# Scan, feed-forward and both norms of layer 0 as one pipeline over blocks of 512 tokens

**Profiler page.** How to read it: one execution, slowest core, us unless ns; L and a number is a source line. 1 busy time by engine, 2 the same in 40 slices (tenths; PEclk the granted TensorE clock), 3 DMA queues, 4 the chain that set the end, 5 groups by cost and what they waited for, 6 DMA issues and landing times. The chain is left out here.

```text
span 2616.3 us, 52637 instructions
## 1 busy us (share of the span) xinstructions
PE 1986.0 (76%) x20743; PEld 1083.8 (41%) x20760; DVE 1296.8 (50%) x2158; ACT 863.1 (33%) x1315; POOL 630.4 (24%) x396
## 2 busy tenths in 40 slices
PE   4888877789999999985777776377689872988810
PEld 1333332234444444432334444266455451678810
DVE  4888889701110011124777777267455437434434
ACT  3555555322222222235644442011133340212213
POOL 4888888700000000000000000011123200710055
PEclk7999999899999999997988897589888865999955
DMA  5555555400000000000344335356312020169922
GB/s 200 185 190 172 187 186 188 149 33 0 0 0 0 0 0 0 0 1 14 82 115 99 83 84 147 62 177 216 73 22 24 1 98 24 50 197 279 287 71 79
DMA packets 263070, 247.02 MB, mean 94 GB/s; under 512 B 146639, under 2 KB 215312, under 8 KB 262800
## 3 DMA queue, kind: packets, MB, share of 16 engines
q1 hardware_dynamic: 242818, 225.93, 29.3%
q0 software_dynamic: 5632, 12.59, 1.5%
q10 hardware_dynamic: 14478, 6.50, 0.9%
HBM read 181.01 MB, written 55.57 MB: 90 GB/s over the span
## 5 line engine op out<-in xcount | busy, mean ns | idle before, releaser
L408 POOL TENSOR_TENSOR read<-state,crow 128x1024 f32<-128x1024 f32 x128 | 300.7, 2353 | 70.5 <-DVE state L446 70.4
L691 DVE SCALAR_TENSOR_TENSOR X<-p_out,scales,X 128x512 f32 (+1 forms) x16 | 12.0, 750 | 492.6 <-PE p_out L637 492.6
L210 PE MATMUL p_y<-read,centre 128*128 128x512 f32 x512 | 250.7, 607 | 2.3 <-DVE inject L431 1.0
L629 PE MATMUL p_hid<-act,h 128*128 128x512 f32 x512 | 221.6, 593 | 7.5 <-DVE act L685 7.5
L321 ACT ACTIVATE decay<-dt,negA 128x512 f32<-128x512 f32 x256 | 175.3, 687 | 143.6 <-DVE state L446 143.3
L629 PE MATMUL p_hid<-gate,h 128*128 128x512 f32 x512 | 221.0, 592 | 0.0
L446 DVE TENSOR_TENSOR_SCAN state<-decay,state,inject 128x512 f32<-128x512 f32 x128 | 163.2, 1275 | 5.8
L1056 POOL MEMSET V<- 128x256 f32 x1 | 0.3, 312 | 682.0 <-POOLq L475 682.0
L446 DVE TENSOR_TENSOR_SCAN state<-decay,inject 128x512 f32<-128x512 f32 x128 | 154.5, 1207 | 0.5 <-ACT decay L321 0.4
L629 PEld LDWEIGHTS p_hid<-act,h 128*128 128x128 f32 x512 | 96.6, 190 | 132.5 <-issue 130.8
L199 PE MATMUL p_row<-parts,select 128*128 128x512 bf16 x164 | 70.5, 430 | 104.1 <-DVE inject L431 103.8
(11 more groups left out here) (266 smaller groups left out, 3661.5 us busy)
## 6 DMA issues: line engine op xcount, KB each, us to landing
crow<-row_scratch SPq DMA_DIRECT2D x128, 512.0 KB, 3.8
wts<-in_experts SPq DMA_DIRECT2D x96, 384.0 KB, 4.2
scan_in<-record_scratch SPq DMA_DIRECT2D x32, 768.0 KB, 4.3
brow<-row_scratch SPq DMA_DIRECT2D x40, 512.0 KB, 5.0
record_scratch<-rec SPq DMA_DIRECT2D x8, 2560.0 KB, 12.3
slot_scratch<-zeros SPq DMA_DIRECT2D x12, 512.0 KB, 4.8
xin<-slot_scratch SPq DMA_DIRECT2D x96, 64.0 KB, 4.0
result_scratch<-ys ACTq DMA_DIRECT2D x96, 64.0 KB, 3.9
```

What stands on the lines that cost most here:

```text
L210: mm = nc.tensor.matmul(p_y[:, h, :], centre[:, :], read[:, k % READS, half[h]], start=False, stop=(n == NSTATE - 1))
L408: nc.gpsimd.tensor_tensor(read[:, k % READS, :], state[:, k % STATES, :], crow[:, k % CROWS, :], ALU.mult).then_inc(s_read, 1)
L629: mm = nc.tensor.matmul(p_hid[:, i % 4, :], wt[:, k, m * 128:(m + 1) * 128], src[:, h, k, :], start=(k == 0), stop=(k == KT - 1))
```

**Starting point.**

- median of 3 executions: 2623.22 us (2616.1 to 2624.17)
- the profiled execution: 2618.07 us, span of its trace 2616.3 us
- TensorE, VectorE, ScalarE, GpSimd busy: 1986.0, 1296.8, 863.1, 630.4 us
- scan with first norm: from 0 to about 517 us
- feed-forward: from about 527 to about 1147 us
- second norm: to about 1191 us
- layer 1: from there to the end

**Computes.**

```python
def _L0_attn_ref(x, W_xproj, W_dt, b_dt, A_log):
    xp = x @ W_xproj                       # 16 of B, 16 of C, 64 of rank
    Bm, Cm = xp[..., :16], xp[..., 16:32]
    dt = jax.nn.softplus(xp[..., 32:] @ W_dt + b_dt)
    A_bar = jnp.exp(-jnp.exp(A_log) * dt[:, :, None, :])
    Bu = Bm[:, :, :, None] * dt[:, :, None, :] * x[:, :, None, :]
    # h[t] = A_bar[t] * h[t-1] + Bu[t], along the 1024 tokens
    return jnp.einsum('bsn,sbnd->bsd', Cm, h_all)

def _L0_ffn_ref(x, ...):
    h = jax.nn.silu(_tlin(x, w1_w, w1_s)) * _tlin(x, w2_w, w2_s)   # 128 -> 512
    h = jax.nn.gelu(_tlin(h, h1_w, h1_s), approximate=False)       # 512 -> 512
    h = jax.nn.gelu(_tlin(h, h2_w, h2_s), approximate=False)       # 512 -> 512
    return _tlin(h, w3_w, w3_s)                                    # 512 -> 128

x = _layernorm(x + _L0_attn_ref(x, ...))
x = _layernorm(x + _L0_ffn_ref(x, ...))
```

**Patch.** The three stages become one loop over 16 blocks of 512 tokens. In step i the engines work on the feed-forward of block i, the scan of block i+1 and the projections of block i+2. All injections are now on GpSimd, from one transfer per state that spreads the rows of B and C together. The decay lies in SBUF. The last state of a block's first half is kept in `carry`. VectorE adds the reads of two states before TensorE sums them, 8 products per block in place of 16. The centring of the second norm is folded into w3 and a product with the centring matrix. The functions for layer 1 stay, but the gathers of the last stage are issued without a wait per group, on one semaphore per group, and a table of ScalarE is asked for ahead of that stage. The diff, cut to its core; the functions that it replaces stand above.

```diff
-POOL_STATES = (3, 6, 9, 12, 15)
-CROWS, BROWS = 4, 2
-INJECTS, STATES, DECAYS, READS = 4, 3, 3, 8
-WEIGHTS = 8
+INJECTS, STATES, READS, PAIRS, ROWS = 4, 4, 4, 4, 6
+EARLY = 12
...
+            def rows_out(j):
+                sp.wait_ge(s_bcf, j + 1)
+                sp.dma_start(rows[j], bcf[DTR:DTR + 2 * N, j % 2, :]).then_inc(s_rows, 16)
+
+            def row_in(k):
+                j, n = k // N, k % N
+                sp.wait_ge(s_rows, 16 * (j + 1))
+                if k >= ROWS:
+                    sp.wait_ge(s_read, k - ROWS + 1)
+                both = rows[j].rearrange("(g n) t -> n g t", n=N)[n:n + 1]
+                sp.dma_start(brow[:, k % ROWS, :, :], both.broadcast_to([D, 2, T])).then_inc(s_brow[k % ROWS], 16)
+            for k in range(NB * N):
+                if k % N == 13 and real(k // N + 1):
+                    rows_out(k // N + 1)
+                row_in(k)
...
+            def projected(q):
+                if q:
+                    pe.wait_ge(s_dt, q)
+                if q == HALVES:
+                    pe.wait_ge(s_x1, 16)
+                if q == 2 * HALVES:
+                    pe.wait_ge(s_xrest, 16)
+                nc.tensor.matmul(p_in[0:DTR + 2 * N, :], wproj[:, :], tokens(q), start=True, stop=True).then_inc(s_proj, 1)
+
+            def step_size(q):
+                pe.wait_ge(s_bcf, q + 1)
+                pe.wait_ge(s_low, q + 1)
+                nc.tensor.matmul(p_in[:, :], wdt[:, :], low[:, :], start=True, stop=True).then_inc(s_z, 1)
+
+            def centred_x(j):
+                if j:
+                    pe.wait_ge(s_y1, j)
+                nc.tensor.matmul(p_y[:, :], centre[:, :], tokens(j), start=True, stop=False)
+
+            def summed(j, p):
+                g = SUMS * j + p
+                pe.wait_ge(s_pair, g + 1)
+                nc.tensor.matmul(p_y[:, :], centre[:, :], pair[:, g % PAIRS, :], start=False,
+                                 stop=(p == SUMS - 1)).then_inc(s_sum, 1)
+
+            def variance1(j):
+                pe.wait_ge(s_sq1, j + 1)
+                if j >= 2:
+                    pe.wait_ge(s_log2, j - 1)
+                nc.tensor.matmul(p_var[:, :], mean_w[:, :], square[:, 0, :], start=True, stop=True).then_inc(s_var1, 1)
+
+            def variance2(i):
+                pe.wait_ge(s_sq2, i + 1)
+                pe.wait_ge(s_log1, min(i + 2, NB))
+                nc.tensor.matmul(p_var[:, :], mean_w[:, :], square[:, 1, :], start=True, stop=True).then_inc(s_var2, 1)
+
+            def gate_up(i, m):
+                bank = 2 * (m % 2)
+                if m == 0:
+                    pe.wait_ge(s_y1, i + 1)
+                if m >= 2:
+                    pe.wait_ge(s_gate, KT * i + m - 1)
+                elif i:
+                    pe.wait_ge(s_act2, KT * (i - 1) + bank + 1)
+                nc.tensor.matmul(p_hid[:, bank, :], w1[:, m * 128:(m + 1) * 128], tokens(i), start=True, stop=True).then_inc(s_g, 1)
+                if m >= 2:
+                    pe.wait_ge(s_prod, KT * i + m - 1)
+                elif i:
+                    pe.wait_ge(s_act2, KT * (i - 1) + bank + 2)
+                nc.tensor.matmul(p_hid[:, bank + 1, :], w2[:, m * 128:(m + 1) * 128], tokens(i), start=True, stop=True
+                                 ).then_inc(s_u, 1)
+
+            def hidden1(i, m):
+                if m % 2:
+                    pe.wait_ge(s_prod, KT * i + 3 + m // 2)
+                else:
+                    pe.wait_ge(s_gate, KT * i + 3 + m // 2)
+                for k in range(KT):
+                    if m == 0:
+                        pe.wait_ge(s_prod, KT * i + k + 1)
+                    mm = nc.tensor.matmul(p_hid[:, m, :], h1[:, k, m * 128:(m + 1) * 128], act0[:, k, :],
+                                          start=(k == 0), stop=(k == KT - 1))
+                mm.then_inc(s_mm1, 1)
+
+            def hidden2(i, m, part):
+                for k in part:
+                    if k == 0:
+                        pe.wait_ge(s_act1, KT * i + m + 1)
+                    if m == 0:
+                        pe.wait_ge(s_act1, KT * i + k + 1)
+                    mm = nc.tensor.matmul(p_hid[:, m, :], h2[:, k, m * 128:(m + 1) * 128], gate[:, k, :],
+                                          start=(k == 0), stop=(k == KT - 1))
+                if part[-1] == KT - 1:
+                    mm.then_inc(s_mm2, 1)
+
+            def output(i):
+                if i:
+                    pe.wait_ge(s_y2, i)
+                nc.tensor.matmul(p_out[:, :], centre[:, :], tokens(i), start=True, stop=False)
+                for k in range(KT):
+                    pe.wait_ge(s_act2, KT * i + k + 1)
+                    mm = nc.tensor.matmul(p_out[:, :], w3c[:, k, :], act0[:, k, :], start=False, stop=(k == KT - 1))
+                mm.then_inc(s_mm3, 1)
+
+            def folded():
+                pe.wait_ge(s_f, 16 * 6)
+                pe.wait_ge(s_sc, 1)
+                for k in range(KT):
+                    mm = nc.tensor.matmul(p_hid[:, k, 0:D], w3[:, k * 128:(k + 1) * 128], scaled_centre[:, :], start=True, stop=True)
...
+            for i in range(-2, NB + 1):
+                f, c, q = real(i), real(i + 1), real(i + 2)
+                if c:
+                    summed(i + 1, 1)
+                if f:
+                    gate_up(i, 0)
+                if q:
+                    projected(i + 2)
+                if f:
+                    gate_up(i, 1)
+                if real(i - 1):
+                    variance2(i - 1)
+                if c:
+                    summed(i + 1, 2)
+                if f:
+                    gate_up(i, 2)
+                    gate_up(i, 3)
+                if q:
+                    step_size(i + 2)
+                if i == -1:
+                    folded()
+                if i == 0:
+                    pe.wait_ge(s_folded, KT)
+                for m in range(KT):
+                    if f:
+                        hidden1(i, m)
+                    if c and m < 3:
+                        summed(i + 1, 3 + m)
+                for m in range(KT):
+                    if f:
+                        hidden2(i, m, (0, 1))
+                    if c and m == 2:
+                        variance1(i + 1)
+                    if f:
+                        hidden2(i, m, (2, 3))
+                    if c and m < 2:
+                        summed(i + 1, 6 + m)
+                if f:
+                    output(i)
+                if q:
+                    centred_x(i + 2)
+                    summed(i + 2, 0)
...
+            def decayed(j, n):
+                act.wait_ge(s_dt, j + 1)
+                if j:
+                    act.wait_ge(s_state, N * (j - 1) + n + 1)
+                nc.scalar.activation(decay[:, n, :], dt[:, j % 2, :], ACT.Exp, scale=negA[:, n:n + 1]).then_inc(s_decay, 1)
...
+            for i in range(-2, NB + 1):
+                f, c, q = real(i), real(i + 1), real(i + 2)
+                if real(i - 1):
+                    squared2(i - 1)
+                if f:
+                    gated(i, 0)
+                if q:
+                    rows_kept(i + 2)
+                    rank_kept(i + 2)
+                if f:
+                    for m in range(1, KT):
+                        gated(i, m)
+                    nc.scalar.preload_act_table_set(LN_EXP)
+                if q:
+                    softened(i + 2)
+                if i == -2:
+                    act.wait_ge(s_a, 1)
+                if real(i - 1):
+                    factor2(i - 1)
+                if c:
+                    for n in range(EARLY, N):
+                        decayed(i + 1, n)
+                if i == -1:
+                    act.wait_ge(s_fold, 1)
+                    for k in range(KT):
+                        nc.scalar.copy(w3c[:, k, :], p_hid[:, k, 0:D]).then_inc(s_folded, 1)
+                if f:
+                    for m in range(KT):
+                        gelu1(i, m)
+                    if c:
+                        nc.scalar.preload_act_table_set(LN_EXP)
+                if q:
+                    for n in range(EARLY - 4):
+                        decayed(i + 2, n)
+                if c:
+                    squared1(i + 1)
+                if q:
+                    for n in range(EARLY - 4, EARLY - 2):
+                        decayed(i + 2, n)
+                if c:
+                    factor1(i + 1)
+                if q:
+                    for n in range(EARLY - 2, EARLY):
+                        decayed(i + 2, n)
+                if f:
+                    for m in range(KT):
+                        gelu2(i, m)
+                    if not c:
+                        nc.scalar.preload_act_table_set(LN_EXP)
...
+            def dt_times_x(j):
+                pool.wait_ge(s_dt, j + 1)
+                if j >= 2:
+                    pool.wait_ge(s_inj, N * (j - 1))
+                nc.gpsimd.tensor_tensor(dtx[:, j % 2, :], dt[:, j % 2, :], tokens(j), ALU.mult).then_inc(s_dtx, 1)
```

(104 more changed lines are left out.)

**Predicted.** TensorE was to bound layer 0's joined loop: 70 + 797 - 13 + 32 + 5 = 891 us against 1191, saving 300. With 17 us from gathers, 2623 - 300 - 17 = 2306, stated as 2315 us for added waits, between 2260 and 2385.

**Effect.** New time over old: 0.927, so faster.

| | before | after |
|---|---|---|
| median | 2621.91 us | 2430.9 us (2423.8 to 2432.78, 4 executions) |
| ratio | | 0.927 (95% interval 0.9245 to 0.9294) |
| span of the profiled execution | 2616.3 us | 2427.5 us |
| layer 0 done, first transfer of layer 1 issued | 1194.05 us | 1022.48 us |
| first gather of the last stage issued | 2497.58 us | 2325.36 us |

The kernel is faster, by 189 us between the two spans where some 310 were forecast. Layer 0 gave 171.6 us of them (1194.05 - 1022.48), the gathers 14.3 us (99.96 us from the first to the last issued, then 85.66). The rest, 2.9 us, is small change in layer 1 and in the tail. The gathers gave nearly the 17 us that were forecast; the shortfall lies in layer 0, where 300 us were.

A forecast was written before the change was run, and what follows sets the result against it.

The forecast's parts named there:

- The gathers: Last gather stage: without the waits of about 2.5 us after each of 8 groups, seven go, saving 17 us.
- the plan of the sum: Layer 0: 70 + 797 - 13 + 32 + 5 = 891 us, against 1191 before, 300 us saved.
- the term for the pace of the joined loop: Joined loop of layer 0: TensorE sets the pace, 49.8 us a block, 797 us for 16 blocks.
- The step that failed: Joined loop, per block: GpSimd 39 us and VectorE some 31 us, both below TensorE's 49.8 us.
- The 2 us of TensorE waiting per block: Joined loop: the engines' orders fit nearly, so TensorE waits 2 us per block, 32 us in all.
- The number for TensorE itself: Feed-forward: 704 products took 604 us, so 0.86 us each; the new loop issues 58 per block.
- Start and end: Layer 0: about 70 us before the first feed-forward product, TensorE doing 13 us of its products then; tail 5 us.
- Saving of the stages: Layer 0: laying the feed-forward under the scan ends it at 891 us against 1191, 300 us saved.
- The slower side: Joined loop: scan and feed-forward in series per block, 16 x 85 = 1360 us, kernel about 2790 us; slower 0.02.

**Why the prediction was wrong.**

Forecast were 2315 us (2260 to 2385); measured were 2430.9. The direction and the plan of the sum were right; the term for the pace of the joined loop was not, and two small ones were off as well.

**The step that failed:** the forecast gave GpSimd 39 us per block of 512 tokens and VectorE 31 us, each by itself and side by side, both under TensorE's 49.8 us, and concluded that TensorE sets the pace. Their durations were read where the scan took its decay from PSUM. The change puts the decay in SBUF and adds 8 pair additions per block with both operands in SBUF, and such VectorE operations and GpSimd's products do not run at the same time. In the kernel after, scans grew from 1.21-1.28 to 2.05 us, GpSimd's products to 1.77-1.86 us for 512 elements (1.26 alone), and the two engines together need 58.7 us per block, more than TensorE's 49.8. That is the main cause of the missing gain. What meets nobody keeps its time, though its operands lie in SBUF: the first scan of the kernel after took 1.23 us and its last pair addition 0.69, where those beside GpSimd took 2.05 and 1.74. The cause was shown by one line in each direction: moving the decay to SBUF in the kernel before cost 211 us (2621.47 to 2832.37), and moving it back to PSUM in the new loop without the feed-forward gained 231 us (2376.39 to 2144.97, one execution each). Even then the two engines needed 44.0 us per block and not the 39 of the forecast, since 33 products 1.22 us apart make 40 us and the pair additions and GpSimd still took turns; that is under TensorE's 49.8.

The rule stands in the Trainium skill, SBUF — State Buffer, section "Who interferes with whom": a VectorE instruction with two inputs in SBUF contends with a GpSimd instruction that reads SBUF. The Trainium skill, SBUF — State Buffer, section "SBUF: two separate sides", says that whichever of the two starts first has the shared ports for the whole instruction, and the other waits. The traces agree: the ends of scans and products come one at a time, about every 1.1 us, and in the kernel before with its decay moved to SBUF the injection on VectorE, with one operand in PSUM, kept its 0.66 us.

**The price of it.** Against TensorE's own pace the turns cost (58.7 - 49.8) x 16 = 142 us. The forecast had put layer 0's end at 891 us; it came at 1022, 131 us later. Of these, (58.7 - 51.8) x 16 = 110 us are the pace, with the forecast's 2 us of waiting per block counted in. The other 20 or so are what lies outside the 16 rounds: 23 us before the first injection and 58 us behind the last scan make 81 us, where the forecast had 70 - 13 + 5 = 62. With GpSimd's products done on half their columns only, and every wait left as it was, TensorE set the pace, layer 0 ended at 868 us in place of 1022, and the kernel took 2270.19 us. Those 155 us are the pace and a shorter start, for there block 0 took less time too.

**The 2 us of TensorE waiting per block** that the forecast allowed for the fixed order of the four engines were not there: in that half-width kernel a block took 49.79 us, its 58 products and no gap. The number for TensorE itself, 0.86 us per product from 604 us of busy time over 704 products, was exact. At full width TensorE did wait within a block, 3.0 us at one place for VectorE's product of gate and up, but with GpSimd's work halved that wait was gone under the same order. In the half-width kernel, where TensorE is the limit as forecast, the sum that was to give an end of layer 0 at 891 us would have been 23 us too high.

**Start and end.** Some 70 us were forecast before the first feed-forward product. In the kernel after it starts at 104 us: 23 us until the first injection, 58.8 us of scan, the last sum and the norm until 98 us, and then three products that stand ahead of it in TensorE's list. With GpSimd's work halved the first feed-forward product started at 82 us, so 70 was too short by 12 us even there.

**Saving of the stages.** The rest of the mechanism held: the feed-forward, 615 us before, lies nearly all under the scan. Only 58 us stand alone: 14 us in which the last block but one ends, and 44 us of the last block.

**The gathers** were forecast to give 17 us. From the first to the last one issued it was 14.3 us: 99.96 us before, 85.66 after. The forecast counted the whole transfer of 2.5 us for each of seven waits. But 1.25 us pass from one gather to the next without a wait too, and 2.7 to 2.9 us passed with one, so a wait cost 1.4 to 1.6 us. GpSimd's idle time between gathers fell by 10.7 us, and the issues themselves took 3.6 us less together (71.0 and 67.4 us). That the total came near 17 is in part luck.

**The slower side** was priced as a series of scan and feed-forward by the waits, 85 us a block. Nothing like it was seen. The loss against the forecast came by another way, through two engines that keep each other waiting without a semaphore.

**What to carry to other kernels.**

A duration read from a trace holds for the place of its operands too. Before stages are laid over each other, look at what each VectorE operation reads: in these kernels it ran beside GpSimd with one operand in PSUM (a scan took 1.21 us) and took turns with both in SBUF (2.2 to 2.3 us). Then the two engines' times add up, and the sum of the two, not the larger, goes against the other engines. When PSUM is short, the tile that leaves it should not be an operand of the longest VectorE operation beside a busy GpSimd. In the trace, two engines whose records both grow without a named wait, and whose ends alternate, were the mark of it.

**What the runs showed of the hardware beyond that.**

A turn costs less than a record alone. A 512-element product on GpSimd lasts 1.26 us by itself and a scan 1.23 us, yet where they take strict turns an end comes every 1.05 to 1.15 us, and four products, two scans and one pair addition (0.69 us alone) take 7.17 us, where the records alone would add up to 8.2 us. So on the average 0.15 us of each of the seven records, (8.2 - 7.17) / 7, lies under its neighbour's, even where the two engines take turns.

The granted clock of TensorE was at 0.62 in the stretch from 60 to 120 us of the kernel after, when it worked for 28 of 60 us, and the two records of one product took 2.07 us together at 65 us after the start, where they took 1.02 us later in the loop, with the clock at 0.95 and above: there the clock stood at the lower of its two levels, 1.2 GHz, and later nearly always at 2.4 GHz. With the scan alone the clock stayed at 0.53 to 0.57, TensorE being busy for 40% (decay in SBUF) and 50% (in PSUM) of the time. It cost nothing in either of these two kernels, since GpSimd was busy throughout.
